# Orders of their own for the first four and last three steps of a software-pipelined convolution stage

## The chip, the cores and the metric

One core of a Trainium2 chip runs the whole kernel. The metric is the device time of one execution in microseconds (us), the median of several.

## The reference

Two layers of pre-norm attention and mixture of experts; the second layer's "attention" is a long convolution. The change lies in this convolution and in the routing of the layer behind it.

```python
# x: 32 sequences x 256 tokens x 128
h = gelu(ln(x) @ mod_w1 + mod_b1)
mod = h @ mod_w2 + mod_b2
modulated = (ln(x) @ in_w + in_b) * mod
y = irfft(rfft(modulated, n=L) * rfft(kernel, n=L))
x = x + (y @ out_w + out_b)
# then: layer norm, logits = xt @ gate_w.T, softmax, top 2 of 8 experts,
# tokens sorted by expert, silu(x@w1)*(x@w3)@w2 per expert, plus a shared expert
```

## The kernel before

The convolution stage handles 64 tiles of 128 tokens in 8 groups of 8 tiles, software-pipelined over 14 steps, c = -3 to 10. Each piece of work has a lag that says which group it handles in step c: adding the first layer's expert output and its statistics +2, the third layer norm's transposes +1, the projections and gelu 0, the spectrum and the way back -1, the fourth layer norm and the choice of experts -2, the shared expert, the ranks, the slots and the scatter of rows to the sorted tensor -3. So a step near either end runs only part of the list: steps -3 to 0 fill the pipeline, steps 8 to 10 drain it. Every engine has its own list of this work for a step, one list for all steps; semaphores tie the lists together. The eight PSUM banks are shared by 30 uses per step, and the order of the uses on TensorE says how many fills and drains each one waits for. The second layer's expert stage follows, and its first load waits until all rows are scattered.

Of the kernel before, what the change touches and what calls it, by code (L numbers as in the profile page):

```python
# [1415 lines left out]
NSTEP = NT // GT  # L1416
# [6 lines left out]
def convolution_phase(nc, ctx, env, m0, m1):  # L1423
# [4 lines left out]
    A, B, L, M, Y, Z, W = 3, 2, 1, 0, -1, -2, -3  # L1428
# [13 lines left out]
    proj = sb(ctx, "proj", [P, TPB, GS, D], F32)  # L1442
    hT = sb(ctx, "modT", [P, HT, GTOK], F32)
    mod = sb(ctx, "mod", [P, TPB, GS, D], F32)
# [49 lines left out]
    MOD_STEPS, CHOICES, EXPONENTS = 6, 16, 13  # L1494
    SLOT_POOL, SLOT_DVE, PAGE_STEPS = 11, 9, 11

    USES = [("rank", 0, W), ("gate", 1, W), ("proj", 1, M), ("gate", 0, W), ("spec", 1, Y), ("up", 4, M),
            ("spec", 0, Y), ("up", 0, M), ("up", 1, M), ("proj", 0, M), ("up", 3, M), ("up", 5, M),
            ("up", 2, M), ("shared_up", 1, W), ("out", 0, Y), ("x4T", 0, Z), ("shared_up", 0, W), ("shared_down", 1, W),
            ("out", 1, Y), ("up", 6, M), ("up", 7, M), ("x4T", 1, Z), ("shared_down", 0, W), ("logits", 0, Z),  # L1500
            ("x3T", 0, L), ("mod", 0, M), ("mod", 1, M), ("back", 0, Y), ("x3T", 1, L), ("back", 1, Y)]
    BANK = [3, 5, 3, 6, 4, 7, 0, 6, 5, 2, 0, 1, 5, 6, 4, 0, 1, 6, 1, 3, 0, 1, 4, 5, 1, 2, 5, 6, 7, 1]

    def on(c, lag):
        return 0 <= c + lag < NSTEP

    def use(c, name, k):

        at_use = next(n for n, (x, part, _) in enumerate(USES) if (x, part) == (name, k))
        b = BANK[at_use]  # L1510
        mine = [(n, lag) for n, (_, _, lag) in enumerate(USES) if BANK[n] == b]
        before = 1
        before += sum(on(q, lag) for q in range(-A, c) for _, lag in mine)
        before += sum(on(c, lag) for n, lag in mine if n < at_use)
        return b, before

    def all_uses(name):

        b = use(0, name, 0)[0]
        return b, 1 + sum(NSTEP for other in BANK if other == b)  # L1520

    def full(eng, c, name, k):

# [22 lines left out]
    def tensor_program(pe):  # L1546
# [116 lines left out]
        def rank(c):  # L1663
            if on(c, W):
# [8 lines left out]
                                            stop=(back_by == GT), skip_group_check=True)  # L1673
                last.then_inc(done, 1)

        def step(c):
            rank(c)
            gate(c, 1)
            project(c, 1)
            gate(c, 0)  # L1680
            spectrum(c, 1)
            up(c, 4)
            spectrum(c, 0)
            up(c, 0)
            up(c, 1)
            project(c, 0)
            up(c, 3)
            up(c, 5)
            up(c, 2)
            shared_up(c, 1)  # L1690
            mix_channels(c, 0)
            transpose4(c, 0)
            shared_up(c, 0)
            shared_down(c, 1)
            mix_channels(c, 1)
            up(c, 6)
            up(c, 7)
            transpose4(c, 1)
            shared_down(c, 0)
            logits(c)  # L1700
            transpose3(c, 0)
            modulate(c, 0)
            modulate(c, 1)
            back(c, 0)
            transpose3(c, 1)
            back(c, 1)

        for c in range(-A, NSTEP - W):
            step(c)
        pe.wait_ge(page_step, PAGE_STEPS)  # L1710
        b, uses = all_uses("rank")
        pe.wait_ge(drained[b], uses)
# [6 lines left out]
    def scalar_program(act):  # L1719
        nc.scalar.preload_act_table(ACT.Gelu)  # L1720

        def gelu(c, k):
            if on(c, M):
                f, half = k // 2, k % 2
                src, done = full(act, c, "up", k)
                nc.scalar.activation(hT[:, f, half * 512:(half + 1) * 512], src[:, :], ACT.Gelu,
                                     bias=w.mod_b1[:, f:f + 1]).then_inc(done, 1)

        def normalise3(c, half):
            if on(c, L):  # L1730
                q = c + L
                act.wait_ge(shift0_done, q + 1)
                if q > 0:
                    full(act, c - 1, "x3T", half)
                for t in range(4 * half, 4 * half + 4):
                    nc.scalar.activation(xn3[:, t, :], X[:, q * GT + t, :], ACT.Identity,
                                         bias=shift0[:, t:t + 1], scale=rstd0[q % 2][:, t:t + 1]
                                         ).then_inc(xn3_done, 1)

        def normalise4(c, half):  # L1740
            if on(c, Z):
                q = c + Z
                act.wait_ge(shift_done, q + 1)
                need(act, rows_out[q % 2], 16 * GT * (q // 2))
                for t in range(4 * half, 4 * half + 4):
                    nc.scalar.activation(rows[q % 2][:, t, 0:D], X[:, q * GT + t, :], ACT.Identity,
                                         bias=shift[:, t:t + 1], scale=rstd1[:, t:t + 1]).then_inc(xn4_done, 1)

        def copy4(c, half):
            if on(c, Z):  # L1750
                if on(c, W):
                    full(act, c, "gate", half)
                    full(act, c, "shared_up", half)
                if on(c - 1, Z):
                    full(act, c - 1, "logits", 0)
                src, done = full(act, c, "x4T", half)
                nc.scalar.activation(xn4T[:, half * 512:(half + 1) * 512], src[:, :], ACT.Copy).then_inc(done, 1)

        def copy3(c, half, unread):

            if on(c, L):
                if on(c, M):
                    full(act, c, "proj", 0)
                    full(act, c, "proj", 1)
                    for k in unread:
                        full(act, c, "up", k)
                src, done = full(act, c, "x3T", half)
                nc.scalar.activation(xn3T[:, half * 512:(half + 1) * 512], src[:, :], ACT.Copy).then_inc(done, 1)

        def copy_out(c, half):  # L1770
            if on(c, Y):
                if on(c - 1, Y):
                    full(act, c - 1, "back", half)
                src, done = full(act, c, "out", half)
                nc.scalar.activation(out_spec[:, half, :], src[:, :], ACT.Copy).then_inc(done, 1)

        def exponent(c):
            if on(c, Z):
                act.wait_ge(choice, CHOICES * (c + Z) + EXPONENTS)
                nc.scalar.activation(soft[:, :, :], soft[:, :, :], ACT.Exp).then_inc(soft_exp, 1)  # L1780

        def silu(c, half):
            if on(c, W):
                if on(c - 1, W):
                    copied(act, c - 1, "shared_up", half)
                src, done = full(act, c, "gate", half)
                nc.scalar.activation(gate_s[:, half, :], src[:, :], ACT.Silu).then_inc(done, 1)

        def copy_ranks(c):
            if on(c, W):  # L1790
                need(act, slot_pool, SLOT_POOL * (c + W - 1) + 2)
                src, done = full(act, c, "rank", 0)
                nc.scalar.activation(rank_rows.rearrange("p t e -> p (t e)")[:, :], src[:, 0:COLS + CL], ACT.Copy
                                     ).then_inc(done, 1)

        def step(c):
            copy_ranks(c)
            silu(c, 0)
            silu(c, 1)
            gelu(c, 4)  # L1800
            gelu(c, 1)
            gelu(c, 0)
            normalise4(c, 0)
            gelu(c, 3)
            gelu(c, 5)
            normalise4(c, 1)
            copy4(c, 0)
            normalise3(c, 0)
            copy_out(c, 1)
            copy_out(c, 0)  # L1810
            gelu(c, 2)
            copy4(c, 1)
            gelu(c, 7)
            gelu(c, 6)
            exponent(c)
            normalise3(c, 1)
            copy3(c, 0, ())
            copy3(c, 1, ())

        for c in range(-A, NSTEP - W):  # L1820
            step(c)

    def vector_program(dve):
        env.conv_weights_wait(dve)
# [251 lines left out]
        def page_experts():  # L2076
# [33 lines left out]
            for k in range(m1.picks):  # L2110
                nc.vector.tensor_copy(m1.down_at[:, 0:m1.NJ, k], bank[b][0:1, k * P:k * P + m1.NJ]
                                      ).then_inc(m1.sorted, 1)

        def step(c):
            add_back_even(c)
            add_back_odd(c)
# [22 lines left out]
            fold(c)  # L2139
            weigh_two(c)  # L2140

        for c in range(-A, NSTEP - W):
            step(c)
        page_experts()

    def gpsimd_program(pool):
# [81 lines left out]
        def scatter(c):  # L2228

            if on(c, W):  # L2230
# [11 lines left out]
                for t in range(GT):  # L2242
# [2 lines left out]
                        ap=m1.slot_i[:, at:at + 1], axis=0), in_=rows[q % 2][:, t, :], in_offset=None  # L2245
                        ).then_inc(rows_out[q % 2], 16)

        def step(c):
            deviation4(c)
            add_crossed(c, 0)  # L2250
            add_crossed(c, 1)
            place(c)
            out_bias(c)
            move_over(c)
            deviation3(c)
            scatter(c)
            next_page(c)

        for c in range(-A, NSTEP - W):
            step(c)  # L2260

    def sync_program(sp):
        env.conv_weights_wait(sp)
# [350 lines left out]
```

## Time and profile before

| | before |
|---|---|
| median of 3 runs | 1322.44 us (1318.18 to 1325.57) |
| the profiled execution | 1328.25 us |
| its span | 1326.5 us |
| granted TensorE clock, mean | 0.943 |
| TensorE (PE) busy | 1120.8 us, 84% |
| VectorE (DVE) busy | 853.4 us, 64% |
| Pool busy | 768.6 us, 58% |
| ScalarE (ACT) busy | 628.7 us, 47% |

The profile shows one execution; times in it are us from the start of its span. The busy share is a mean over stages with different limits. The convolution stage lies between about 788 and 1133 us.

### The profile page before, as it was taken

Reading aid. Unit: us, or ns where it says so; the run is one execution under the profiler, and the core shown is the slowest. Engines: PE = TensorE matmul, PEld = TensorE weight load, DVE = VectorE, ACT = ScalarE, POOL = GpSimd, SP = SyncE. Lnnn points to the kernel's source line nnn. Section 1 sums busy time; section 2 is a strip of 40 time slices with the busy share of each in tenths; the row PEclk is TensorE's granted clock in tenths of the full one; section 3 lists DMA queues with packets and bytes.
Section 4 is the critical chain, followed back from the end, with each engine's and each line's share of the span. In section 5 each row is a group of like instructions: output and inputs, shape, how many; then the busy total and the mean of one; then the engine's idle time right before and its main releaser. Section 6 shows DMA issues by size and latency. Waiting matters only on the chain. (4 is left out here: it accounts for less than half of the span.)

```text
span 1326.5 us, 32250 instructions
## 1 busy us (share of the span) xinstructions
PE 1120.8 (84%) x9202; PEld 829.8 (63%) x9203; DVE 853.4 (64%) x2424; ACT 628.7 (47%) x1463; POOL 768.6 (58%) x1057
## 2 busy tenths in 40 slices
PE   1599999999999986588899986989999945599995
PEld 0477677777777763255566653767777633487885
DVE  4478788888988864522366643568777754366664
ACT  1166576676766754011244423355556522244542
POOL 5377677878778742277166642225665554355554
PEclk9999899999999988699999986989999977699998
DMA  9555566565565532974122217431111100243331
GB/s 206 138 127 133 129 147 144 140 148 136 150 146 140 140 87 62 304 228 131 37 78 76 76 49 227 143 93 36 50 35 39 37 33 32 80 117 102 110 83 37
DMA packets 157511, 146.05 MB, mean 110 GB/s; under 512 B 22713, under 2 KB 144172, under 8 KB 152192
## 3 DMA queue, kind: packets, MB, share of 16 engines
q1 hardware_dynamic: 144832, 123.63, 36.8%
q0 software_dynamic: 10560, 21.27, 4.7%
q8 instruction: 36, 0.59, 0.2%
q10 hardware_dynamic: 2048, 0.27, 0.2%
q14 instruction: 35, 0.29, 0.1%
HBM read 78.48 MB, written 63.07 MB: 107 GB/s over the span
## 5 line engine op out<-in xcount | busy, mean ns | idle before, releaser
L715 DVE TENSOR_REDUCE neg_max<-s 128x2 f32<-128x512 f32 (+1 forms) x384 | 246.0, 676 | 14.5 <-PE s L287 14.2
L504 ACT ACTIVATE probs<-st 128x512 f32<-128x512 f32 x384 | 215.5, 596 | 69.5 <-PE st L310 66.4
L774 POOL TENSOR_SCALAR_AFFINE_SELECT probs<-probs 128x512 f32<-128x512 f32 x256 | 158.7, 636 | 92.4 <-ACT probs L504 91.7
L287 PE MATMUL s<-Ks,Qs 128*128 128x128 bf16 (+1 forms) x1536 | 157.6, 227 | 37.5 <-DMA Qs<-zeros_bf 36.3
L1280 PE MATMUL e_gb<-e_gu,e_xsT 128*128 x522 | 180.0, 456 | 0.5 <-DVE e_h L1335 0.2
L287 PEld LDWEIGHTS s<-Ks,Qs 128*128 128x128 bf16 (+1 forms) x1536 | 116.8, 101 | 65.2 <-DMA Qs<-zeros_bf 26.6
L310 PE MATMUL st<-Qs,Ks 73*128 73x256 bf16 (+1 forms) x1024 | 152.3, 252 | 3.9 <-DMA Qs<-shiftT 1.3
L1317 ACT ACTIVATE e_gate<-e_gb,e_xs 128x128 f32<-128x128 f32 (+1 forms) x261 | 94.3, 397 | 114.9 <-PE e_gb L1280 114.9
L1240 POOL DMA_INDIRECT out<-e_ys,e_at x91 | 89.4, 983 | 78.0 <-DVE e_ys L1346 36.0
L1329 DVE COPY e_hT<-e_hb 128x256 f32<-128x256 f32 x170 | 72.1, 424 | 91.2 <-PE e_hb L1289 91.2
L1240 POOL DMA_INDIRECT e_y_rows<-e_ys,e_at x79 | 77.7, 983 | 65.2 <-issue 36.1
L333 PE MATMUL o<-probs,V 128*32 128x256 f32 (+1 forms) x2048 | 111.5, 336 | 0.2
L1335 DVE SCALAR_TENSOR_TENSOR e_h<-e_gb,e_xs,e_gate 128x128 f32<-128x128 f32 (+1 forms) x261 | 93.2, 386 | 26.7 <-ACT e_gate L1317 19.3
L1299 PE MATMUL e_yb<-e_down,e_hT 128*128 x680 | 104.0, 276 | 0.0
L2244 POOL DMA_INDIRECT e_sorted_x<-xn,e_slot_i x64 | 64.7, 1011 | 55.6 <-issue 31.3
L1280 PEld LDWEIGHTS e_gb<-e_gu,e_xsT 128*128 128x128 f32 x522 | 87.1, 193 | 11.5 <-issue 5.0
L310 PEld LDWEIGHTS st<-Qs,Ks 73*128 73x128 bf16 x1024 | 75.0, 102 | 24.1 <-issue 12.5
L1299 PEld LDWEIGHTS e_yb<-e_down,e_hT 128*128 128x128 f32 x680 | 89.3, 192 | 0.8 <-issue 0.8
L944 PE MATMUL e_r<-xT,e_shared_gu 128*128 (+1 forms) x128 | 64.8, 653 | 26.3 <-DVE e_hidden L1086 26.3
L1311 ACT ACTIVATE e_xsT<-e_xb 128x128 f32<-128x128 f32 x170 | 47.1, 277 | 72.8 <-PE e_xb L1272 66.7
L1289 PEld LDWEIGHTS e_hb<-ident,e_h 128*128 128x128 f32 x340 | 47.7, 141 | 49.7 <-issue 38.7
L333 PEld LDWEIGHTS o<-probs,V 128*32 128x32 f32 x2048 | 54.0, 110 | 39.3 <-issue 5.7
(241 smaller groups left out, 2247.8 us busy)
## 6 DMA issues: line engine op xcount, KB each, us to landing
Ks<-k_parts SPq DMA_DIRECT2D x96, 192.0 KB
Qs<-q_parts SPq DMA_DIRECT2D x96, 192.0 KB
e_sorted_x<-pad SPq DMA_DIRECT2D x5, 2470.0 KB, 12.2
e_xs<-e_sorted_x SPq DMA_DIRECT2D x41, 264.0 KB, 3.0
k_parts<-parts SPq DMA_DIRECT2D x32, 192.0 KB, 2.1
q_parts<-parts SPq DMA_DIRECT2D x32, 192.0 KB, 2.4
e_xf<-e_sorted_x SPq DMA_DIRECT2D x22, 256.0 KB, 3.1
e_sorted_x<-pad SPq DMA_DIRECT2D x1, 5214.0 KB, 24.4
```

The lines of the kernel that those rows point to most:

```text
L287: last = nc.tensor.matmul(dst[:, at:at + P], Qs[p][rows, h0 + h, t * P:(t + 1) * P], Ks[p][rows, h0 + h, k * P:(k + 1) * P], start=(at == ...
L310: last = nc.tensor.matmul(out, k, q, start=(at == 0), stop=(at == len(heads) - 1), skip_group_check=True)
L333: last = nc.tensor.matmul(out, V[p][:, k, GH * g + h, :], pr, start=(k == 0 and not second), stop=(k == TPB - 1 and second == 1), skip_gro ...
L504: nc.scalar.activation(probs[g][:, part * 512:(part + 1) * 512], st_bank[i % ST_BANKS][:, :], ACT.Exp, scale=scale).then_inc(exp_done, 1)
L715: nc.vector.tensor_reduce(by_tile[:, t, h1:h1 + nh], s_bank[i % S_BANKS][:, 0:nh * (t + 1) * P].rearrange("p (h k) -> p h k", h=nh), AX.X, ...
L774: nc.gpsimd.affine_select(out=tile, in_=tile, compare_op=ALU.is_ge, fill=0.0, base=0, pattern=[[0, GH], [1, P]], channel_multiplier=-1).th ...
L1240: nc.gpsimd.indirect_dma_start(out=m.y_rows, out_offset=bass.IndirectOffsetOnAxis(ap=at[g % IRING][:, t % GROUP:t % GROUP + 1], axis=0), i ...
L1280: last = nc.tensor.matmul(gu_bank[r % 2][:, 2 * F * k:2 * F * (k + 1)], xsT[r % 2][:, :], w.gu[:, bass.ds(offsets[k], 2 * F)], start=(k == 0),
L1299: last = nc.tensor.matmul(y_bank[r % 2][:, :], hT[r % HRING][:, f, :], w.down[:, bass.ds(offsets[k] + part * D, D)], start=(f == 0), stop= ...
L1317: nc.scalar.activation(gate[r % HRING][:, F * k:F * (k + 1)], gu_bank[r % 2][:, 2 * F * k:2 * F * k + F], ACT.Silu, scale=xs[r // GROUP % ...
L1329: nc.vector.tensor_copy(hT[r % HRING][:, :, :], h_bank[r % 2][:, :, :]).then_inc(h_copied, 1)
L1335: nc.vector.scalar_tensor_tensor(out=h[r % HRING][:, F * k:F * (k + 1)], in0=gu_bank[r % 2][:, 2 * F * k + F:2 * F * (k + 1)], scalar=xs[r ...
```

## The change

The steps 1 to 7 keep the order of before. Steps -3 to 0 and steps 8 to 10 each get a list of their own on TensorE, ScalarE, VectorE and Pool. The functions that the lists call, the banks and the lags stay; the wait counts are worked out from the lists in force at each step. Cut to its core (of TensorE's lists, what the lags leave in force at either end is among the lines shown):

```diff
+    FIRST_USES = [("up", 0), ("x4T", 0), ("up", 1), ("up", 5), ("shared_up", 1), ("up", 3), ("proj", 0), ("back", 0),
+            ("proj", 1), ("up", 4), ("logits", 0), ("shared_up", 0), ("up", 7), ("gate", 0), ("up", 6), ("up", 2),
+            ("x3T", 0), ("shared_down", 0), ("gate", 1), ("mod", 0), ("mod", 1), ("back", 1), ("spec", 0), ("x3T", 1),
+            ("x4T", 1), ("shared_down", 1), ("out", 0), ("rank", 0), ("spec", 1), ("out", 1)]
...
+    LAST_USES = [("up", 7), ("up", 0), ("proj", 0), ("x3T", 0), ("up", 2), ("rank", 0), ("spec", 0), ("gate", 0),
+            ("gate", 1), ("up", 6), ("shared_up", 0), ("shared_up", 1), ("spec", 1), ("shared_down", 1), ("out", 0), ("out", 1),
+            ("shared_down", 0), ("up", 1), ("x4T", 0), ("up", 4), ("proj", 1), ("x3T", 1), ("x4T", 1), ("mod", 0),
+            ("mod", 1), ("up", 5), ("logits", 0), ("back", 0), ("up", 3), ("back", 1)]
+    BODY = range(1, 8)
+
+    def uses_at(c):
+        return USES if c in BODY else FIRST_USES if c < BODY.start else LAST_USES
...
         before = 1
-        before += sum(on(q, lag) for q in range(-A, c) for _, lag in mine)
-        before += sum(on(c, lag) for n, lag in mine if n < at_use)
+        for q in range(-A, c + 1):
+            for other in uses_at(q):
+                if q == c and other == (name, k):
+                    break
+                before += BANK_OF[other][1] == b and on(q, BANK_OF[other][0])
         return b, before
...
# every engine:
-        for c in range(-A, NSTEP - W):
+        for c in range(-A, BODY.start):
+            first_step(c)
+        for c in BODY:
             step(c)
+        for c in range(BODY.stop, NSTEP - W):
+            last_step(c)
...
# ScalarE
+        def first_step(c):
+            gelu(c, 0)
+            silu(c, 1)
+            normalise4(c, 0)
+            gelu(c, 5)
+            gelu(c, 3)
+            gelu(c, 1)
+            normalise3(c, 0)
+            gelu(c, 4)
+            copy_out(c, 0)
+            copy_ranks(c)
+            gelu(c, 7)
+            gelu(c, 6)
+            gelu(c, 2)
+            silu(c, 0)
+            copy4(c, 0)
+            copy_out(c, 1)
+            normalise3(c, 1)
+            copy3(c, 0, ())
...
+        def last_step(c):
+            copy3(c, 0, (0, 2, 4, 6))
+            copy3(c, 1, (1, 3, 5, 7))
+            gelu(c, 1)
+            copy_ranks(c)
+            gelu(c, 6)
+            gelu(c, 3)
+            gelu(c, 0)
+            silu(c, 0)
+            silu(c, 1)
+            normalise3(c, 0)
+            gelu(c, 2)
+            gelu(c, 5)
+            gelu(c, 4)
+            normalise4(c, 0)
+            copy_out(c, 0)
+            normalise4(c, 1)
+            copy_out(c, 1)
+            copy4(c, 0)
+            gelu(c, 7)
+            normalise3(c, 1)
+            copy4(c, 1)
+            exponent(c)
...
# VectorE
+        def first_step(c):
+            take_logits(c)
+            add_shared(c, 0)
+            shift3(c)
+            shift4(c)
+            add_back_even(c)
+            add_bias(c, 0)
+            add_bias(c, 1)
+            add_experts(c)
+            statistics3(c)
+            hide(c, 0)
+            add_shared(c, 1)
+            moments3(c)
...
+        def last_step(c):
+            add_back_even(c)
+            add_bias(c, 0)
+            add_experts(c)
+            add_back_odd(c)
+            statistics4(c)
+            moments4(c)
+            filter_spectrum(c, 0)
+            new_pages(c)
+            hide(c, 1)
+            shift4(c)
+            filter_spectrum(c, 1)
+            shift3(c)
+            hide(c, 0)
+            add_shared(c, 1)
+            add_bias(c, 1)
+            slots(c)
+            add_shared(c, 0)
+            statistics3(c)
+            take_logits(c)
+            multiply(c, 0)
+            multiply(c, 1)
+            moments3(c)
+            pick_two(c)
+            name_pair(c)
+            fold(c)
+            weigh_two(c)
...
# Pool
+        def first_step(c):
+            add_crossed(c, 0)
+            place(c)
+            deviation4(c)
+            scatter(c)
+            deviation3(c)
+            add_crossed(c, 1)
+            move_over(c)
+            next_page(c)
+            out_bias(c)
...
+        def last_step(c):
+            place(c)
+            deviation4(c)
+            add_crossed(c, 0)
+            add_crossed(c, 1)
+            move_over(c)
+            deviation3(c)
+            next_page(c)
+            scatter(c)
+            out_bias(c)
```

TensorE's first_step and last_step call up, project, transpose3 and the others in the order of FIRST_USES and LAST_USES.

## Rows read from the trace of the kernel before

**Rows 1.** Busy time by stretch: PE, PEld, DVE, ACT, Pool; clock; DMA share; GB/s.

```profile
930.00:960.00 30.00, 29.16 (x186) 21.81 (x185) 22.99 (x79) 19.09 (x37) 19.93 (x26) 1.00 0.14 44
1080.00:1100.00 20.00, 6.16 (x20) 2.69 (x21) 8.06 (x33) 6.20 (x13) 11.78 (x17) 0.69 0.15 54
```

**Rows 2.** Timeline of step 8 and the start of step 9 (start, duration, instruction).

```profile
1082.82 1.10 POOL L2244 DMA_INDIRECT e_sorted_x<-xn,e_slot_i  x1 [6.48 <-DVE xn L2021]
...
1096.37 0.21 DVE L1894 SCALAR_TENSOR_TENSOR c_shift<-c_mv,c_rstd 128x8 f32<-128x8 f32 x1 [8.58 <-POOL c_rstd L2170]
```

**Rows 3.** Timeline of the last group's first scatter issue.

```profile
1128.90 1.08 POOL L2244 DMA_INDIRECT e_sorted_x<-xn,e_slot_i  x1 [1.75 <-issue]
```

**Rows 4.** Timeline of step -1, Pool and VectorE.

```profile
806.79 1.67 POOL L2158 TENSOR_TENSOR c_rstd<-c_var,minus_half 128x8 f32<-128x8 f32 x1
...
808.43 1.23 DVE L1859 TENSOR_TENSOR X<-X,yg 128x1024 f32<-128x1024 f32 x1 [2.12 <-DMA yg<-e_y_rows]
809.57 0.16 DVE L1902 SCALAR_TENSOR_TENSOR c_shift<-c_mv,c_rstd 128x8 f32<-128x8 f32 x1
```

More of the change, by code:

```diff
@@ L1495, in convolution_phase @@
     SLOT_POOL, SLOT_DVE, PAGE_STEPS = 11, 9, 11
[L1497 to L1501, printed above, removed]
@@ L1502, in convolution_phase @@
-    BANK = [3, 5, 3, 6, 4, 7, 0, 6, 5, 2, 0, 1, 5, 6, 4, 0, 1, 6, 1, 3, 0, 1, 4, 5, 1, 2, 5, 6, 7, 1]
+    BANK_OF = {("rank", 0): (W, 3), ("gate", 1): (W, 5), ("proj", 1): (M, 3), ("gate", 0): (W, 6),
+               ("spec", 1): (Y, 4), ("up", 4): (M, 7), ("spec", 0): (Y, 0), ("up", 0): (M, 6),
+               ("up", 1): (M, 5), ("proj", 0): (M, 2), ("up", 3): (M, 0), ("up", 5): (M, 1),
+               ("up", 2): (M, 5), ("shared_up", 1): (W, 6), ("out", 0): (Y, 4), ("x4T", 0): (Z, 0),
+               ("shared_up", 0): (W, 1), ("shared_down", 1): (W, 6), ("out", 1): (Y, 1), ("up", 6): (M, 3),
+               ("up", 7): (M, 0), ("x4T", 1): (Z, 1), ("shared_down", 0): (W, 4), ("logits", 0): (Z, 5),
+               ("x3T", 0): (L, 1), ("mod", 0): (M, 2), ("mod", 1): (M, 5), ("back", 0): (Y, 6),
+               ("x3T", 1): (L, 7), ("back", 1): (Y, 1)}
@@ new lines, in convolution_phase @@
+    FIRST_USES = [("up", 0), ("x4T", 0), ("up", 1), ("up", 5), ("shared_up", 1), ("up", 3), ("proj", 0), ("back", 0),
+            ("proj", 1), ("up", 4), ("logits", 0), ("shared_up", 0), ("up", 7), ("gate", 0), ("up", 6), ("up", 2),
+            ("x3T", 0), ("shared_down", 0), ("gate", 1), ("mod", 0), ("mod", 1), ("back", 1), ("spec", 0), ("x3T", 1),
+            ("x4T", 1), ("shared_down", 1), ("out", 0), ("rank", 0), ("spec", 1), ("out", 1)]
+    USES = [("rank", 0), ("gate", 1), ("proj", 1), ("gate", 0), ("spec", 1), ("up", 4), ("spec", 0), ("up", 0),
+            ("up", 1), ("proj", 0), ("up", 3), ("up", 5), ("up", 2), ("shared_up", 1), ("out", 0), ("x4T", 0),
+            ("shared_up", 0), ("shared_down", 1), ("out", 1), ("up", 6), ("up", 7), ("x4T", 1), ("shared_down", 0), ("logits", 0),
+            ("x3T", 0), ("mod", 0), ("mod", 1), ("back", 0), ("x3T", 1), ("back", 1)]
@@ L1507, in use @@
     def use(c, name, k):
-        at_use = next(n for n, (x, part, _) in enumerate(USES) if (x, part) == (name, k))
-        b = BANK[at_use]
-        mine = [(n, lag) for n, (_, _, lag) in enumerate(USES) if BANK[n] == b]
+        lag, b = BANK_OF[name, k]
         before = 1
-        before += sum(on(q, lag) for q in range(-A, c) for _, lag in mine)
-        before += sum(on(c, lag) for n, lag in mine if n < at_use)
+        for q in range(-A, c + 1):
[3 more added lines that the diff above has]
+                before += BANK_OF[other][1] == b and on(q, BANK_OF[other][0])
         return b, before
     def all_uses(name):
-        b = use(0, name, 0)[0]
-        return b, 1 + sum(NSTEP for other in BANK if other == b)
+        b = BANK_OF[name, 0][1]
+        return b, 1 + sum(NSTEP for _, other in BANK_OF.values() if other == b)
     def full(eng, c, name, k):
@@ L1674, in rank @@
                 last.then_inc(done, 1)
+        def first_step(c):
+            up(c, 0)
+            transpose4(c, 0)
+            up(c, 1)
+            up(c, 5)
+            shared_up(c, 1)
+            up(c, 3)
+            project(c, 0)
+            back(c, 0)
+            project(c, 1)
+            up(c, 4)
+            logits(c)
+            shared_up(c, 0)
+            up(c, 7)
+            gate(c, 0)
+            up(c, 6)
+            up(c, 2)
+            transpose3(c, 0)
+            shared_down(c, 0)
+            gate(c, 1)
+            modulate(c, 0)
+            modulate(c, 1)
+            back(c, 1)
+            spectrum(c, 0)
+            transpose3(c, 1)
+            transpose4(c, 1)
+            shared_down(c, 1)
+            mix_channels(c, 0)
+            rank(c)
+            spectrum(c, 1)
+            mix_channels(c, 1)
         def step(c):
@@ L1706, in step @@
             back(c, 1)
-        for c in range(-A, NSTEP - W):
+        def last_step(c):
+            up(c, 7)
+            up(c, 0)
+            project(c, 0)
+            transpose3(c, 0)
+            up(c, 2)
+            rank(c)
+            spectrum(c, 0)
+            gate(c, 0)
+            gate(c, 1)
+            up(c, 6)
+            shared_up(c, 0)
+            shared_up(c, 1)
+            spectrum(c, 1)
+            shared_down(c, 1)
+            mix_channels(c, 0)
+            mix_channels(c, 1)
+            shared_down(c, 0)
+            up(c, 1)
+            transpose4(c, 0)
+            up(c, 4)
+            project(c, 1)
+            transpose3(c, 1)
+            transpose4(c, 1)
+            modulate(c, 0)
+            modulate(c, 1)
+            up(c, 5)
+            logits(c)
+            back(c, 0)
+            up(c, 3)
+            back(c, 1)
+        for c in range(-A, BODY.start):
+            first_step(c)
+        for c in BODY:
             step(c)
+        for c in range(BODY.stop, NSTEP - W):
+            last_step(c)
         pe.wait_ge(page_step, PAGE_STEPS)
@@ L1794, in copy_ranks @@
                                      ).then_inc(done, 1)
+        def first_step(c):
[19 more added lines that the diff above has]
+            exponent(c)
+            copy3(c, 1, ())
+            normalise4(c, 1)
         def step(c):
@@ L1818, in step @@
             copy3(c, 1, ())
-        for c in range(-A, NSTEP - W):
+        def last_step(c):
[14 more added lines that the diff above has]
+            copy_out(c, 0)
+            normalise4(c, 1)
+            copy_out(c, 1)
+            copy4(c, 0)
+            gelu(c, 7)
+            normalise3(c, 1)
+            copy4(c, 1)
+            exponent(c)
+        for c in range(-A, BODY.start):
+            first_step(c)
+        for c in BODY:
             step(c)
+        for c in range(BODY.stop, NSTEP - W):
+            last_step(c)
     def vector_program(dve):
@@ L2140, in step @@
             weigh_two(c)
-        for c in range(-A, NSTEP - W):
+        def last_step(c):
+            add_back_even(c)
+            add_bias(c, 0)
+            add_experts(c)
+            add_back_odd(c)
+            statistics4(c)
+            moments4(c)
+            filter_spectrum(c, 0)
+            new_pages(c)
+            hide(c, 1)
+            shift4(c)
+            filter_spectrum(c, 1)
+            shift3(c)
+            hide(c, 0)
+            add_shared(c, 1)
+            add_bias(c, 1)
+            slots(c)
+            add_shared(c, 0)
+            statistics3(c)
+            take_logits(c)
+            multiply(c, 0)
+            multiply(c, 1)
+            moments3(c)
+            pick_two(c)
+            name_pair(c)
+            fold(c)
+            weigh_two(c)
+        for c in range(-A, BODY.start):
+            first_step(c)
+        for c in BODY:
             step(c)
+        for c in range(BODY.stop, NSTEP - W):
+            last_step(c)
         page_experts()
@@ L2246, in scatter, with first_step @@
                         ).then_inc(rows_out[q % 2], 16)
+        def first_step(c):
+            add_crossed(c, 0)
[7 more added lines that the diff above has]
+            out_bias(c)
         def step(c):
@@ L2257, in step, with last_step @@
             next_page(c)
-        for c in range(-A, NSTEP - W):
+        def last_step(c):
+            place(c)
[7 more added lines that the diff above has]
+            out_bias(c)
+        for c in range(-A, BODY.start):
+            first_step(c)
+        for c in BODY:
             step(c)
+        for c in range(BODY.stop, NSTEP - W):
+            last_step(c)
     def sync_program(sp):
```

## The prediction

> In the middle of the convolution TensorE is the limit: 29.16 us busy of 30, at full clock. The body keeps that order, so I expect nothing there. In 1080 to 1100 TensorE is busy 6.16 of 20 us, at clock 0.69: the last steps are bound by a chain through Pool, VectorE and small matmuls [rows 1].
>
> The last three steps. Pool may send the eight row tiles of a group only after slots, which VectorE runs behind the choice of experts; eight issues at 1.1 us and more each take about 10 us, and the next group's reciprocal root stands behind them on Pool: VectorE waits 8.58 us for it [rows 2]. The new order runs slots ahead of take_logits and pick_two, and add_shared earlier. Following the new lists by hand, I estimate that the first scatter can then start near 1072.5 instead of 1082.8, the root ends near 1087 instead of 1096.3, and step 9's choice of experts moves up by about 10 us; moving slots ahead of the choice once more gives 3 to 5 us, of which the last step, bound by its shared expert's matmuls and not by Pool's place, gives some back. I put the last group's scatter, now at 1128.90 [rows 3], near 1113: 15.5 us gained, and the second expert stage, whose first load waits for it, starts earlier by as much.
>
> The first four steps. VectorE applied shift3 after the second add_experts; that add waits for its gather until 808.43 and runs 1.23 us, while the root that shift3 needs is there at 808.46; shift3 starts only at 809.57, so about 1.0 us of path goes [rows 4]. Step 0 starts with an up projection that needs half of the transposes, about 0.7 us more, partly lost to a slow clock. I count 1.5 us.
>
> Sum: 15.5 + 1.5 = 17 us, 1322.4 to 1305.4.
>
> The strongest way to end slower: TensorE, less idle in the last steps, is throttled more in the body and in the second expert stage, and a new bank wait holds the drain, so that 17 us gained turn into 8 lost: 1330 us.
>
> Predicted 1305.5 us, 8 in 10 between 1297 and 1315; faster 0.90, within half a per cent 0.07, slower 0.03.

## The result and the profile after

The changed kernel takes 1304.42 us (median of 4 runs, 1300.04 to 1306.32) against 1322.71 us before (4 runs): ratio 0.9856, 95% interval 0.983 to 0.9883, which is 19.0 us less (15.5 to 22.5).

| | before | after |
|---|---|---|
| span of the profiled execution | 1326.5 us | 1301.3 us |
| TensorE busy | 1120.8 us | 1114.1 us |
| VectorE busy | 853.4 us | 854.9 us |
| Pool busy | 768.6 us | 769.8 us |
| mean granted TensorE clock | 0.943 | 0.949 |

The work is the same to within 1%; what changed is idle time. Cutting both traces at the same instructions shows where. The windows below (duration; busy time of PE, PEld, DVE, ACT, Pool; clock; DMA share; GB/s) are the last 46 us or so of the body, the drain from step 8's rank matmul to the second expert stage's first transpose, and all that lies behind it. First the kernel before:

```profile
1007.00:1053.58 46.58, 45.98 (x306) 36.46 (x306) 32.78 (x97) 24.63 (x45) 23.76 (x34) 1.00 0.09 30
1053.58:1143.74 90.16, 40.07 (x188) 25.96 (x187) 41.74 (x142) 21.19 (x38) 47.08 (x73) 0.73 0.15 51
1143.74:1326.50 182.76, 161.70 (x1001) 139.33 (x1001) 112.00 (x364) 81.72 (x273) 93.94 (x114) 0.96 0.32 87
```

The same stretches of the changed kernel, and the one that answers to the drain's window in [rows 1] (1072 to 1092):

```profile
1000.00:1045.66 45.66, 45.06 (x300) 35.55 (x300) 31.91 (x95) 23.73 (x42) 23.56 (x33) 1.00 0.09 31
1045.66:1118.48 72.82, 39.91 (x188) 26.58 (x187) 41.80 (x142) 20.96 (x38) 47.26 (x73) 0.78 0.18 62
1118.48:1301.30 182.82, 161.68 (x1001) 138.96 (x1001) 111.98 (x364) 81.89 (x273) 94.05 (x114) 0.96 0.32 87
...
1072.00:1092.00 20.00, 11.76 (x58) 7.17 (x58) 14.56 (x57) 8.84 (x17) 14.69 (x23) 0.84 0.17 60
```

The drain, from step 8's rank matmul to the expert stage's first transpose, went from 90.16 to 72.82 us: 17.3 us less, with the same 188 matmuls and 73 Pool instructions in it. The expert stage behind it is unchanged (182.8 us in both). The fill, from VectorE's last copy of the filter's taps to step 0's first modulation matmul (827.07, after 820.65), went from 24.53 to 22.14 us. It starts at the first of these rows in the kernel before and at the second in the changed one:

```profile
802.54 0.16 DVE L1833 COPY spare<-c 128x1 f32<-128x1 f32 x1 [1.55 <-PE c L1552]
...
798.51 0.16 DVE L1972 COPY spare<-c 128x1 f32<-128x1 f32 x1 [1.55 <-PE c L1571]
```

The rest of the spans' difference of 25.2 us lies where nothing was changed: 4.0 us ahead of the fill and 1.5 us in the body, where early in the body the clock was 0.93 in the one execution and 0.97 in the other. The medians are 18.3 us apart, so these 5.5 us belong to the two executions shown and not to the change.

The timeline of the changed kernel, for the rows [rows 2, 3, 4] (start, duration, instruction, idle time before it and what ended it):

```profile
804.47 0.17 DVE L2041 SCALAR_TENSOR_TENSOR c_shift<-c_mv,c_rstd 128x8 f32<-128x8 f32 x1 [2.19 <-POOL c_rstd L2357]
804.88 1.22 DVE L1998 TENSOR_TENSOR X<-X,yg 128x1024 f32<-128x1024 f32 x1 [0.24 <-DMA yg<-e_y_rows]
...
1066.83 1.10 POOL L2443 DMA_INDIRECT e_sorted_x<-xn,e_slot_i  x1 [2.37 <-DVE xn L2212]
...
1081.17 0.16 DVE L2033 SCALAR_TENSOR_TENSOR c_shift<-c_mv,c_rstd 128x8 f32<-128x8 f32 x1
...
1085.84 1.12 POOL L2443 DMA_INDIRECT e_sorted_x<-xn,e_slot_i  x1 [1.50 <-DVE xn L2212]
...
1103.70 1.18 POOL L2443 DMA_INDIRECT e_sorted_x<-xn,e_slot_i  x1 [3.31 <-DVE xn L2212]
...
1112.81 0.97 POOL L2443 DMA_INDIRECT e_sorted_x<-xn,e_slot_i  x1 [0.30 <-issue]
1115.47 0.36 SPq L1361 DMA_DIRECT2D e_xs<-e_sorted_x  x1
```

VectorE's shift3 now stands ahead of add_experts, and step 9's shift4 has no idle time in front of it where [rows 2] show 8.58 us. The first scatters of steps 8, 9 and 10 start 21.2, 40.2 and 58.0 us after step 8's rank matmul. Before it was 29.2, 57.4 and 75.3. The last scatter's issue ends at 1113.78, but the load that waits for its rows starts at 1115.47. The Trainium skill, "Perfetto Trace Analysis", section "DMA Instruction — SWDGE (GPSIMD)", says that the reported end of such a DMA is the end of its descriptor generation and not of its data movement. The gap of 1.69 us here agrees with that.

### The profile page after: what moved, and what is told of

Read it like the earlier page. It is cut to its first block and busy times, and to the rows that moved or that the text cites. A ratio compares the mean times of both kernels' runs of the same rounds, so it can differ in the third digit from the quotient of the medians.

```text
span 1301.3 us, 32251 instructions
## 1 busy us (share of the span) xinstructions
PE 1114.1 (86%) x9201; PEld 825.4 (63%) x9203; DVE 854.9 (66%) x2424; ACT 629.5 (48%) x1463; POOL 769.8 (59%) x1057
## 5 line engine op out<-in xcount | busy, mean ns | idle before, releaser
L2443 POOL DMA_INDIRECT e_sorted_x<-xn,e_slot_i x64 | 64.9, 1014 | 50.2 <-issue 29.2
L1280 PEld LDWEIGHTS e_gb<-e_gu,e_xsT 128*128 128x128 f32 x522 | 87.0, 193 | 11.7 <-issue 5.2
L310 PEld LDWEIGHTS st<-Qs,Ks 73*128 73x128 bf16 x1024 | 74.3, 102 | 23.8 <-issue 12.5
L1289 PEld LDWEIGHTS e_hb<-ident,e_h 128*128 128x128 f32 x340 | 47.6, 141 | 49.8 <-issue 38.7
L333 PEld LDWEIGHTS o<-probs,V 128*32 128x32 f32 x2048 | 53.9, 110 | 39.1 <-issue 5.2
## 6 DMA issues: line engine op xcount, KB each, us to landing
e_sorted_x<-pad SPq DMA_DIRECT2D x5, 2470.0 KB, 12.3
e_sorted_x<-pad SPq DMA_DIRECT2D x1, 5214.0 KB, 24.6
```

Source lines behind the costliest of these rows:

```text
L310: last = nc.tensor.matmul(out, k, q, start=(at == 0), stop=(at == len(heads) - 1), skip_group_check=True)
L333: last = nc.tensor.matmul(out, V[p][:, k, GH * g + h, :], pr, start=(k == 0 and not second), stop=(k == TPB - 1 and second == 1), skip_gro ...
L1280: last = nc.tensor.matmul(gu_bank[r % 2][:, 2 * F * k:2 * F * (k + 1)], xsT[r % 2][:, :], w.gu[:, bass.ds(offsets[k], 2 * F)], start=(k == 0),
L2443: nc.gpsimd.indirect_dma_start(out=m1.sorted_x, out_offset=bass.IndirectOffsetOnAxis(ap=m1.slot_i[:, at:at + 1], axis=0), in_=rows[q % 2][ ...
```

## What held the drain: a chain read from the trace of before

Between two scatters the old lists make one serial chain. The kernel before, timeline of step 9:

```profile
1094.66 1.68 POOL L2170 TENSOR_TENSOR c_rstd<-c_var,minus_half 128x8 f32<-128x8 f32 x1
...
1096.62 3.18 ACT L1746 ACTIVATE xn<-X,c_shift,c_rstd 128x128 f32<-128x128 f32 x8 [8.87 <-DVE c_shift L1894]
...
1098.32 1.12 PE L1563 MATMUL c<-ident,xn 128*128 128x128 f32 x4 [9.19 <-ACT xn L1746]
1099.22 1.91 PE L1650 MATMUL c<-xn4T,e_shared_gu 128*128 128x512 f32 x2
...
1101.27 0.69 DVE L2064 TENSOR_TENSOR c_hidden<-c,c_gate 128x512 f32<-128x512 f32 x1 [4.09 <-PE c L1650]
...
1104.18 0.24 DVE L2046 TENSOR_SCALAR c_page_to<-c_paging,c_page_to 128x28 f32<-128x28 f32 x1
...
1104.49 0.24 POOL L2213 TENSOR_TENSOR c_page_from<-c_page_to,c_paging 128x28 f32<-128x28 f32 x1 [7.33 <-DVE c_page_to L2046]
...
1109.98 0.17 DVE L2055 CAST e_slot_i<-c_slot 128x8 int32<-128x8 f32 x1
...
1111.00 1.10 POOL L2244 DMA_INDIRECT e_sorted_x<-xn,e_slot_i  x1 [4.34 <-DVE c_small L2019]
```

Pool runs the reciprocal root only behind the previous group's eight scatters. Then come shift4, the normalisation, TensorE's transposes, and behind them shared_up(0), though it reads the older group's xn4T and needs none of the transposes. On VectorE hide(0) waits for it, new_pages stands behind the hides although it needs only Pool's place, and slots stands behind the choice of experts. In the changed kernel the same step reads:

```profile
1077.84 2.58 PE L1669 MATMUL c<-xn4T,e_shared_gu 128*128 128x512 f32 x4
...
1079.02 1.70 POOL L2369 TENSOR_TENSOR c_rstd<-c_var,minus_half 128x8 f32<-128x8 f32 x1
...
1079.90 0.24 DVE L2185 TENSOR_SCALAR c_page_to<-c_paging,c_page_to 128x28 f32<-128x28 f32 x1
1080.56 0.69 DVE L2203 TENSOR_TENSOR c_hidden<-c,c_gate 128x512 f32<-128x512 f32 x1 [0.42 <-PE c L1669]
1080.71 0.23 POOL L2412 TENSOR_TENSOR c_page_from<-c_page_to,c_paging 128x28 f32<-128x28 f32 x1
...
1083.26 0.60 PE L1582 MATMUL c<-ident,xn 128*128 128x128 f32 x4
...
1084.03 0.20 DVE L2194 CAST e_slot_i<-c_slot 128x8 int32<-128x8 f32 x1
```

shared_up, new_pages and the first hide run before or beside the root, and the slots are written at 1084.03, before the logits' matmuls start (1086.12). From root to scatter it is 6.8 us instead of 16.3. Six kernels test how much each part of this is worth. The drain and the fill are measured as above; times after step 8's rank matmul are in us:

| | step 8 scatter | step 9 root | step 9 scatter | step 10 rank | step 10 scatter | drain | fill |
|---|---|---|---|---|---|---|---|
| before | 29.2 | 41.1 | 57.4 | 57.1 | 75.3 | 90.2 | 24.5 |
| whole change | 21.2 | 33.4 | 40.2 | 46.3 | 58.0 | 72.8 | 22.1 |
| last steps only | 20.5 | 32.4 | 39.1 | 45.3 | 57.0 | 71.6 | 26.0 |
| first steps only | 29.5 | 41.3 | 58.0 | 57.7 | 75.9 | 90.4 | 20.7 |
| slots ahead, alone | 25.4 | 37.3 | 51.7 | 54.8 | 72.3 | 86.8 | 24.7 |
| last lists of VectorE and Pool | 24.6 | 35.8 | 47.6 | 51.6 | 65.9 | 80.5 | 25.9 |
| few moves, TensorE and VectorE | 23.9 | 38.8 | 48.1 | 53.8 | 67.4 | 82.0 | 24.5 |
| whole change, slots behind | 27.7 | 39.0 | 53.9 | 53.6 | 73.3 | 88.0 | 20.7 |

## Experiments

### Only the last steps' lists

```diff
-            first_step(c)
+            step(c)
```

on all four engines, with USES for FIRST_USES.

> Steps 8 to 10 have the new lists on all four engines, steps -3 to 7 keep the old one. The drain is measured from step 8's rank matmul to the first transpose of the second expert stage: 90.2 us before, 72.8 us with the whole change. If the ends are independent and the drain is where the change earned its time, the drain is 72 to 74 us, the fill (from VectorE's last tap copy to step 0's first modulation matmul, 24.5 us before) stays 24.5, and the kernel is 15 to 18 us faster than before. If the fill's new order helps every later step (a head start kept through the body), this one is under 10 us faster.

Measured: ratio 0.9854 (0.9824 to 0.9884), 1302.67 us against 1319.46, 19.3 us less (15.3 to 23.2). The drain is 71.6 us. The last steps' lists alone have the whole gain within the interval. The fill, 26.0 us, was 1.4 us longer than expected; TensorE's clock rose later in it (last section).

### Only the first steps' lists

```diff
-            last_step(c)
+            step(c)
```

on all four engines, with USES for LAST_USES.

> Steps -3 to 0 have the new lists, steps 1 to 10 the old one. If the ends are independent: the fill takes 22.1 us instead of 24.5, the drain stays 90.2, and the kernel is 1.5 to 3 us faster than before. If the fill's new order helps every later step, it is over 8 us faster.

Measured: ratio 0.9976 (0.9955 to 0.9997), 3.2 us less (0.4 to 5.9). The drain is 90.4 us as before, the fill 20.7. The new order of the first steps leaves the drain as it was.

### Only slots ahead of the choice of experts

```diff
+            if c >= 8:
+                slots(c)
             take_logits(c)
             pick_two(c)
-            slots(c)
+            if c < 8:
+                slots(c)
```

> The kernel before, with a single difference: in steps 8 to 10 VectorE runs slots ahead of take_logits and pick_two. Theory 1, the drain is set by Pool's queue of scatters, which stand ahead of the next group's reciprocal root and place: from the rows of before step 8's scatter can start 5.4 us earlier, step 9's by 5.4 + 3.4 = 8.8 us, step 10's by as much, so the drain goes from 90.2 to about 81 us (79 to 83) and the kernel is about 9 us faster. Theory 2, the drain is set by TensorE's and ScalarE's order (gates, table load, the shared expert's up projections behind the gate's copy), and slots only moves Pool's idle time: drain over 87 us, under 3 us faster.

Measured: ratio 0.9996 (0.998 to 1.0012); drain 86.8 us, 3.3 less. The first theory's numbers missed. Of the second's, the kernel's time holds (under 3 us faster) and the drain lies just under its 87 us. Pool's own waits in this kernel's drain (in total, times, longest) say what took over:

```profile
POOL c_page_from L2216 <- DVE c_page_to L2046: 18.3, 3, 8.0
...
POOL e_sorted_x L2247 <- DVE c_small L1986: 2.1, 1, 2.1
POOL e_sorted_x L2247 <- DVE c_mark L1984: 1.8, 1, 1.8
```

The first scatters of a group now wait 3.9 us for VectorE, against 10.8 in the kernel before. Pool waits instead for new_pages, 18.3 us over three steps; in the kernel before this wait was 14.4 us. The 3.3 us are of one execution, and the timed runs do not show them (0.5 us less, between 2.6 less and 1.6 more), so this move alone is worth something between nothing and 3 us.

### The last lists of VectorE and Pool alone

```diff
# TensorE, ScalarE: steps 8 to 10
-            last_step(c)
+            step(c)
```

with USES for LAST_USES, and the old list in the first steps on every engine.

> Steps 8 to 10 have the new lists on VectorE and Pool only; TensorE and ScalarE and the first steps keep the old one. Theory 1 (Pool's queue of scatters and what releases it): drain 73 to 77 us of the 72.8 that all four lists give, kernel 13 to 17 us faster than before. Theory 2 (TensorE's and ScalarE's order earns the time): drain over 84 us, under 6 us faster.

Measured: ratio 0.9945 (0.9924 to 0.9966), 7.3 us less (4.5 to 10.0); drain 80.5 us, 9.7 less. This lies between the two theories. The same view of this kernel:

```profile
POOL e_sorted_x L2443 <- DVE xn L2212: 16.1, 3, 6.6
...
POOL c_page_from L2412 <- DVE c_page_to L2185: 1.5, 1, 1.5
```

With the two new lists the wait for new_pages falls to 1.5 us, and Pool's scatters wait 16.1 us in total for VectorE, whose last piece of work in front of them is add_shared(0). It is still chained to TensorE's transposes. In step 8 the slots were written at 1067.73, add_shared(0) ran at 1070.01 after 2.11 us of idle time on VectorE for shared_down(0), and the scatter followed at 1071.60. In the whole change this wait is 7.2 us; TensorE's and ScalarE's lists are worth the remaining 7.6 us of drain (80.5 to 72.8); what each of the two is worth was not tested.

### Few moves on TensorE and VectorE

```diff
# TensorE, steps 8 to 10
             shared_up(c, 1)
+            shared_up(c, 0)
+            shared_down(c, 1)
+            shared_down(c, 0)
             mix_channels(c, 0)
             transpose4(c, 0)
-            shared_up(c, 0)
-            shared_down(c, 1)
             mix_channels(c, 1)
             transpose4(c, 1)
-            shared_down(c, 0)
             logits(c)
# VectorE, steps 8 to 10
             filter_spectrum(c, 1)
+            new_pages(c)
             hide(c, 1)
             hide(c, 0)
             add_shared(c, 1)
-            new_pages(c)
             add_shared(c, 0)
+            slots(c)
             take_logits(c)
             pick_two(c)
-            slots(c)
```

> The kernel before with few moves, all in steps 8 to 10: on TensorE shared_up(0) and both shared_down stand behind shared_up(1), ahead of transpose4; on VectorE new_pages stands ahead of both hide, and slots ahead of take_logits. ScalarE and Pool and all earlier steps keep their lists. Theory 1: the drain is one serial chain from scatter to scatter (root, shift4, normalise4, transpose4, shared_up(0), hide(0), new_pages, move_over, slots, scatter), because the old lists put work that needs none of it behind the transposes; cutting it there gives most of the gain: drain 90.2 to 74-77 us, kernel 13 to 16 us faster. Theory 2: the gain needs the new order as a whole, ScalarE's and Pool's too (Pool's place ahead of the root, copies between the normalisations): drain over 81 us, under 9 us faster.

Measured: ratio 0.9966 (0.9942 to 0.9989), 4.5 us less (1.5 to 7.7); drain 82.0 us, 8.1 less. The first theory's 74 to 77 us missed, and the number is the second's. The timeline of step 8 shows a new wait:

```profile
1064.94 0.66 POOL L2224 TENSOR_TENSOR c_ranks<-c_rank_rows,c_paging 128x224 f32<-128x224 f32 x1
1065.02 0.62 DVE L2050 SCALAR_TENSOR_TENSOR c_taken<-c_paging 128x28 int32<-128x28 f32 x1 [1.58 <-POOL c_paging L2223]
...
1067.06 1.29 DVE L2076 TENSOR_TENSOR c_hidden<-c,c_gate 128x512 f32<-128x512 f32 x2
...
1067.89 3.75 PE L1664 MATMUL c<-e_shared_down,c_hidden 128*128 128x128 f32 x16 [8.63 <-DVE c_hidden L2076]
...
1079.51 0.23 DVE L1988 TENSOR_REDUCE c_small<-c 128x8 f32<-128x64 f32 x1 [6.21 <-PE c L1640]
```

new_pages came early in VectorE's list, but Pool's place still stood behind the root and both add_crossed, so VectorE waited 1.58 us for it. The hides, behind shift4, a filter and new_pages, came late, and TensorE, whose list now had both shared_down ahead of the out projections and the transposes, sat idle for 8.63 us. take_logits came 28.9 us after the rank matmul, against 23.8 before and 23.5 in the whole change. The chain was cut in one place and grew in another.

### The whole change with slots behind the choice

```diff
             shift3(c)
             hide(c, 0)
             add_shared(c, 1)
             add_bias(c, 1)
-            slots(c)
             add_shared(c, 0)
...
             pick_two(c)
+            slots(c)
             name_pair(c)
```

> The changed kernel with a single difference: VectorE's last list has slots directly behind pick_two again, as before. Theory 1 (with the rest of the chain cut, the choice of experts is the longest thing left in front of slots): step 8's scatter starts about 7 us later, step 9's and 10's about 14, drain 84 to 88 us instead of 72.8, so most of the gain is gone although moving slots alone on the kernel before took only 3.3 us off the drain. Theory 2 (slots is worth 3 to 4 us wherever the rest stands): drain 76 to 77 us.

Measured: ratio 0.9962 (0.9944 to 0.9979), 5.0 us less (2.8 to 7.4) than before, where the whole change has 19.0 less; drain 88.0 us, step 8's scatter 6.5 us later than with the whole change, step 9's 13.8 and step 10's 15.3. The first theory's numbers hold (the last step's 15.3 a little more than its 14). Pool's waits in the drain of this kernel:

```profile
POOL e_sorted_x L2443 <- DVE c_small L2158: 18.7, 2, 9.7
```

Undoing one line takes 15.2 us of the drain back. On the kernel before the same line brought 3.3, and everything but this line brings 2.2 (90.2 to 88.0).

## Why the prediction was right

**What was measured and why.** The kernel went from 1322.7 to 1304.4 us, 19.0 us less by the ratio (15.5 to 22.5). The cause is the drain of the convolution's pipeline, steps 8 to 10. From step 8's rank matmul to the first transpose of the second expert stage it took 90.2 us before and 72.8 after, with the same instructions. The rows of a group are now scattered without waiting for the next group's choice of experts (slots stands ahead of it) or for its transposes (the shared expert stands ahead of them), and the next stage starts behind the last scatter. With the new lists in the last three steps only, the kernel was 19.3 us faster (15.3 to 23.2); with those in the first four steps only, 3.2 us (0.4 to 5.9).

**The mechanism: two things that each kept the scatter back.** It was forecast that Pool's eight scatter issues of a group, which waited for slots behind the choice of experts, also held back the next group's reciprocal root, and that slots ahead of the choice moves all of it forward. That is what the trace shows in outline: step 9's root starts 7.7 us earlier after step 8's rank matmul, and VectorE's 8.58 us of idle time before shift4 (the fourth layer norm's shift, which needs that root) in step 9 are gone. The scatters still stand ahead of the root (11.8 us from the first scatter to the root before, 12.2 after; the eight issues take 10.0 us, 0.96 each at a pitch of 1.27). What shrank is the way from the root to the next scatter, from 16.3 to 6.8 us. And slots, which the forecast named as the lever, was only half of it. Slots moved ahead alone took 3.3 us off the drain in the trace and nothing measurable off the kernel (ratio 0.9996, 0.998 to 1.0012). Pool then waited 18.3 us for new_pages, the work that gives out new pages of the sorted tensor. VectorE ran it behind the shared expert's hide, which waited for an up projection that TensorE ran behind the new group's transposes. The whole change without the move of slots took 2.2 us off the drain. Only both together gave 17.3 us. Each scatter hung on two strings, the choice of experts and the shared expert's chain, and cutting either leaves the other.

**TensorE and ScalarE.** The forecast counted them only in passing ("add_shared earlier"). The new lists on VectorE and Pool alone brought the drain to 80.5 us and the kernel 7.3 us (4.5 to 10.0) down; the lists of the other two give the last 7.6 us of drain. Most of it is there by step 9's scatter (47.6 us after the rank matmul against 40.2), and the trace of those two lists alone shows why: add_shared(0), which the scatter also needs, waits behind the transposes. Moving the shared expert forward is not enough by itself. In a kernel that moved its matmuls, new_pages and slots but left Pool's list, TensorE sat idle for 8.63 us for the hides, which had come to stand behind new_pages on VectorE, and the drain was 82.0 us.

**The terms of the sum, the drain.** Step 8's first scatter was to come 10.3 us earlier and came 8.1 (29.2 to 21.2 us after the rank matmul), step 9's root 9.3 and came 7.7, step 10's rank matmul about 10 and came 10.8, the last group's first scatter 15.5 and came 17.3. The 15.5 do not follow from the steps named for them: 10 us, and 3 to 5 for slots once more, less what the last step gives back, make at most 15, while 1128.90 to 1113 is 15.9. That the term came out near is in part luck, as the errors had both signs.

The step that failed is the last one: step 10 was said to be bound by its shared expert's matmuls and not by Pool's place (the first two adds on the group's ranks), and to give some of the gain back. It gave 6.5 us more instead. From step 10's rank matmul to its first scatter it took 18.2 us before and 11.7 after. Step 10 in the kernel before, and then in the changed one:

```profile
1118.69 0.69 DVE L2064 TENSOR_TENSOR c_hidden<-c,c_gate 128x512 f32<-128x512 f32 x1 [7.48 <-PE c L1650]
...
1122.62 0.24 POOL L2205 TENSOR_TENSOR c_paging<-c_rank_rows,c_paging 128x28 f32<-128x28 f32 x1
...
1122.90 0.62 DVE L2038 SCALAR_TENSOR_TENSOR c_taken<-c_paging 128x28 int32<-128x28 f32 x1 [0.23 <-POOL c_paging L2205]
```

```profile
1095.83 0.26 POOL L2404 TENSOR_TENSOR c_paging<-c_rank_rows,c_paging 128x28 f32<-128x28 f32 x1
...
1096.19 0.56 DVE L2177 SCALAR_TENSOR_TENSOR c_taken<-c_paging 128x28 int32<-128x28 f32 x1 [3.66 <-POOL c_paging L2404]
```

Before, two things held new_pages (its first instruction writes c_taken), and they ended within 0.3 us of each other. The ranks were copied by 1112.4, but Pool had begun step 9's eight scatters at 1111.00 and came to place only at 1122.62, 11.9 us after the rank matmul (1110.69). VectorE, for its part, ran new_pages behind the hides, the first of which waited 7.48 us for the up projection, and behind the first add_shared, which ended at 1122.67. Afterwards those scatters began at 1085.84, ahead of the rank matmul (1092.00), so place came 3.8 us after it, and VectorE ran new_pages ahead of the hides. So the forecast was half right on what binds the step: the shared expert does, and in the changed kernel VectorE's last waits there are 0.35 and 0.71 us for its matmuls, but Pool's queue bound it in the old order as much. Where slots stood behind the choice again, place came 10.3 us after step 10's rank matmul, and the scatter 19.7.

**The fill.** 1.5 us were forecast. The 1.0 us from shift3 ahead of add_experts is there: from the last tap copy to the first shift 7.0 us before and 6.0 after. The rest, "about 0.7 us, partly lost to a slow clock", was sized too low. In the traces with the old first list the fill took 24.5 to 26.0 us (mean of five 25.1), in those with the new list 20.7 to 22.1 (mean of three 21.2), so the term is about 3.9 us; in the one pair of before and after it is 2.4. The old list put a projection, which needs both halves of the transposes, in front of the first up projection. TensorE went on from the transposes 12.3 us after the tap copy before and 10.3 after, and its clock also rose earlier (last section). In timed runs this term is less sure: the first steps' lists alone were worth 3.2 us (0.4 to 5.9), but the kernel with the last steps' lists alone was as fast, within the intervals, as the whole change.

**Where the sum came out.** 15.5 + 1.5 = 17.0 was forecast; 17.3 + 2.4 = 19.7 stands in the pair of traces, and 19.0 was timed. Both terms were too small, and the sum is 2.0 us short of the gain timed. The way to a slower kernel that was named, a throttled TensorE in the body and the second expert stage, is not there: the expert stage took 182.8 us at clock 0.96 in both, and in the drain the clock rose from 0.73 to 0.78.

## What to carry to other kernels

When one list of work serves all steps of a software pipeline, look at its ends by themselves: an order that costs little while TensorE is full (the last 47 us of the body: 45.98 of 46.58 us busy) may put independent work behind a serial chain when only a few lags are left, and all that stands behind it in that engine's list waits too. Follow back from the last thing that the next stage needs to each thing it waits for, on every engine, and move all of them: here one move was worth 3.3 us of drain alone and 15.2 us with the others in place, so a trial of that move alone would have thrown it away. A move that lifts an instruction above its producer's place in another engine's list can just move the wait, so the lists have to be looked at together.

## What the runs showed of the hardware that was not expected

The time at which TensorE's clock rose made the fill vary by 1.4 us between kernels with the same lists there. The clock stands at 0.50, the 1.2 GHz level, while the taps are made one matmul at a time and while TensorE idles behind the first normalisation, and goes to 1.00, 2.4 GHz, some us after TensorE has taken up the projections. The kernel before, and then the one with only the last steps changed, each some 15 us behind its last tap copy:

```profile
817.00:820.00 3.00, 3.00 (x7) 1.16 (x7) 2.14 (x5) 0.69 (x1) 0.00 (x0) 0.82 1.09 339
820.00:823.00 3.00, 3.00 (x14) 1.81 (x13) 2.54 (x16) 2.17 (x4) 0.83 (x2) 1.00 1.10 329
```

```profile
814.35:817.35 3.00, 3.00 (x4) 1.11 (x4) 2.24 (x6) 0.69 (x1) 0.00 (x0) 0.50 1.10 340
817.35:820.35 3.00, 3.00 (x13) 1.80 (x12) 2.39 (x16) 1.27 (x2) 0.93 (x2) 0.86 1.09 336
```

The first has a mean of 0.82 in the window 14.5 to 17.5 us behind the copy, the second still 0.50 there. Its fill took 26.0 us instead of 24.5. From windows of 1 us, the moment of the rise in all eight traces can be estimated, as the share of a window at 1.00 follows from its mean:

| | rise, us behind the tap copy | fill |
|---|---|---|
| old first list, three traces | 15.4 to 15.7 | 24.5 to 24.7 |
| old first list, two traces | 18.3 | 25.9 to 26.0 |
| new first list, two traces | 11.5 and 11.7 | 20.7 |
| new first list, the whole change | 14.5 | 22.1 |

With either list a rise that comes 2.8 us later goes with a fill 1.4 us longer, which is what 2.8 us at half the clock would cost. So the pair of before and after, 2.4 us apart, compares the earlier rise of the old list with the later one of the new; early with early and late with late, the fills are 3.9 and 3.8 us apart. An estimate from these figures: about 2 us are TensorE's earlier start behind the transposes (10.3 instead of 12.3 us after the tap copy), and about 2 us the rise that comes 3.9 us earlier. The forecast had the clock take part of the gain; it gave more. Why the rise came at two different times with the same lists was not tested.
